# High and low part of the small LoRA weights side by side in one 272-column product, the two sums added by VectorE

### Which function is being tuned?

```python
def _L0_ffn_ref(x, W_base, b_base, W_router, A_stack, B_stack):   # 8 experts, rank 16, top 2
    logits = xf @ W_router.T
    probs = jax.nn.softmax(logits, axis=-1)
    topk_p, topk_i = jax.lax.top_k(probs, TOP_K)
    topk_p = topk_p / jnp.sum(topk_p, axis=-1, keepdims=True)
    combine = jnp.sum(jax.nn.one_hot(topk_i, NUM_EXPERTS, dtype=xf.dtype) * topk_p[..., None], axis=1)
    h = jnp.einsum('nd,erd->ner', xf, A_stack)
    h = h * combine[..., None]
    lora_out = jnp.einsum('ner,eor->no', h, B_stack) * SCALING
    base_out = xf @ W_base.T + b_base
    return base_out + lora_out

x = x + 0.5 * _L0_ffn_ref(_layernorm(x), ...)      # ffn_a
x = x + _L0_attn_ref(_layernorm(x), ...)           # alibi
x = x + 0.5 * _L0_ffn_ref(_layernorm(x), ...)      # ffn_c
x = x + 0.5 * _L1_ffn_ref(_layernorm(x), ...)      # ffn_d
x = x + _L1_attn_ref(_layernorm(x), ...)           # wide
x = x + 0.5 * _L1_ffn_ref(_layernorm(x), ...)      # ffn_f
```

### Which lines change?

The two parts of the A and router weights lie side by side in one tile. Per step of k, high x by both parts is one matmul of 272 columns, and low x by the high part is a second one of 136 columns, added onto the first 136. The sum over the second 136 columns is copied by ACT into a small double buffer, and DVE adds it to the first 136 in PSUM; that addition, and no longer ACT's copy, writes `down` and releases the bank.

```diff
@@ -292,11 +292,13 @@
-        ar_hi, ar_lo = sb("ar_hi", [P, KT, ER + EXPERTS], F32R), sb("ar_lo", [P, KT, ER + EXPERTS], F32R)
+        ar = sb("ar", [P, KT, 2, ER + EXPERTS], F32R)
+        ar_hi, ar_lo = ar[:, :, 0, :], ar[:, :, 1, :]
...
+        down_lo, s_down_lo = sb("down_lo", [P, 2, ER + EXPERTS]), sem("down_lo")
@@ -370,8 +372,12 @@
                     for t in range(half * TB, half * TB + TB):
+                        if t >= 2:
+                            act.wait_ge(s_down, t - 1)
                         act.wait_ge(s_ar, t + 1)
-                        act.activation(down[:, t, :], core.bank(2 + t % 2, ER + EXPERTS), ACT.Copy).then_inc(s_down, 1)
+                        act.activation(down_lo[:, t % 2, :], core.psum[:, (2 + t % 2) * BANK + ER + EXPERTS:
+                                                                       (2 + t % 2) * BANK + 2 * (ER + EXPERTS)],
+                                       ACT.Copy).then_inc(s_down_lo, 1)
@@ -403,6 +409,11 @@
+                def add_parts(t):
+                    dve.wait_ge(s_down_lo, t + 1)
+                    dve.tensor_tensor(down[:, t, :], core.bank(2 + t % 2, ER + EXPERTS), down_lo[:, t % 2, :], ALU.add
+                                      ).then_inc(s_down, 1)
+
@@ -413,10 +424,14 @@
                 norm_apply_dve(dve, norm, SECOND_HALF[0:2])
+                add_parts(0)
                 weights_lo_dve(dve, w, BASE_PARTS[0:2])
                 norm_apply_dve(dve, norm, SECOND_HALF[2:4])
+                add_parts(1)
                 weights_lo_dve(dve, w, BASE_PARTS[2:4])
+                add_parts(2)
                 weights_lo_dve(dve, w, (UP_PART,))
+                add_parts(3)
                 dve.wait_ge(s_const, 3)
                 for half in range(B):
                     tiles = range(half * TB, half * TB + TB)
@@ -424,6 +439,9 @@
                         dve.wait_ge(s_out, TB)
                         for t in FIRST_HALF:
                             moments_tile_dve(dve, ahead, t)
+                    if half == 1:
+                        for t in tiles:
+                            add_parts(t)
                     dve.wait_ge(s_down, TB * (half + 1))
@@ -482,9 +500,12 @@
                         if t >= 2:
                             pe.wait_ge(s_down, t - 1)
                         cols = slice(t * P, (t + 1) * P)
+                        both = core.bank(2 + t % 2, 2 * (ER + EXPERTS))
                         for k in range(KT):
-                            ins = product(pe, core.bank(2 + t % 2, ER + EXPERTS), core.xt_hi[:, k, cols],
-                                          core.xt_lo[:, k, cols], ar_hi[:, k, :], ar_lo[:, k, :], k == 0, k == KT - 1)
+                            pe.matmul(both, core.xt_hi[:, k, cols], ar[:, k, :, :].rearrange("p a c -> p (a c)"),
+                                      start=k == 0, stop=False)
+                            ins = pe.matmul(both[:, 0:ER + EXPERTS], core.xt_lo[:, k, cols], ar_hi[:, k, :],
+                                            start=False, stop=k == KT - 1)
                         ins.then_inc(s_ar, 1)
```

### What does the profiler show before the change?

One profiled execution on the slowest core, in us unless ns is written; L12 is line 12 of the kernel. 1 busy time (PEld: TensorE's weight loads), 2 busy tenths in 40 slices (PEclk: granted clock), 3 DMA queues, 4 the chain that ended last, 5 costly groups with the idle time before them and its releaser, 6 DMA issues. The chain is left out here.

```text
span 1633.2 us, 24954 instructions
## 1 busy us (share of the span) xinstructions
PE 1549.8 (95%) x8874; PEld 1267.6 (78%) x8874; DVE 950.0 (58%) x2457; ACT 648.7 (40%) x1297; POOL 287.4 (18%) x326
## 2 busy tenths in 40 slices
PE   7899987978988999999999999999999999999799
PEld 6675543566867888888888888888888888888687
DVE  6667777466354656556556556565565565655652
ACT  2135665322313444534434434344344343443241
POOL 3203432130210211201202102012021020120120
PEclk9999997989999999999999999999999999999999
DMA  3256664112020101101101011011010010100021
GB/s 97 60 161 169 192 193 125 65 46 84 1 67 25 52 14 39 51 0 51 39 13 51 15 37 51 0 51 39 13 51 24 27 51 1 50 13 1 2 83 52
DMA packets 79319, 88.14 MB, mean 54 GB/s; under 512 B 16328, under 2 KB 49360, under 8 KB 79264
## 3 DMA queue, kind: packets, MB, share of 16 engines
q1 hardware_dynamic: 79264, 87.42, 18.3%
HBM read 68.04 MB, written 19.23 MB: 53 GB/s over the span
## 5 line engine op out<-in xcount | busy, mean ns | idle before, releaser
L900 POOL TENSOR_TENSOR wide_wo_lo<-wide_stage_o,wide_wo_hi 128x1024 fp32r<-128x1024 f32 x16 | 38.3, 2394 | 728.8 <-ACT wide_wo_hi L896 728.8
L57 PE MATMUL psum<-wide_wv_hi,xt_hi 128*128 128x256 f32 x512 | 146.0, 285 | 1.2 <-DVE wide_v_lo L1014 1.2
L739 ACT ACTIVATE wide_probs<-wide_probs,wide_shift 128x128 f32<-128x128 f32 (+3 forms) x256 | 140.8, 553 | 6.3 <-DVE wide_shift L730 6.3
L58 PE MATMUL psum<-wide_wv_lo,xt_hi 128*128 128x256 f32 x512 | 142.9, 279 | 0.0
L59 PE MATMUL psum<-wide_wv_hi,xt_lo 128*128 128x256 f32 x512 | 142.6, 278 | 0.0
L780 ACT ACTIVATE wide_pt_hi<-psum 128x1280 fp32r<-128x1280 f32 x64 | 79.4, 1241 | 149.3 <-PE psum L773 149.3
L1616 DVE CUSTOM_DVE_ANT_0 alibi_scrap<-psum,alibi_mask 128x512 f32<-128x512 f32 (+3 forms) x256 | 111.2, 487 | 33.7 <-PE psum L1774 33.3
L1007 DVE TENSOR_TENSOR x<-psum,x 128x512 f32<-128x512 f32 x128 | 88.1, 688 | 48.5 <-PE psum L59 44.9
L726 DVE CUSTOM_DVE_ANT_0 wide_probs<-psum,wide_mask 128x128 f32<-128x128 f32 (+3 forms) x256 | 110.4, 488 | 0.0
L1014 DVE TENSOR_TENSOR wide_v_lo<-psum,wide_v_hi 128x256 fp32r<-128x256 f32 x128 | 54.2, 423 | 94.3 <-ACT wide_v_hi L982 94.3
L57 PE MATMUL psum<-wide_wo_hi,wide_o_hi 128*128 128x512 f32 x256 | 107.0, 418 | 1.5 <-DVE wide_o_lo L1014 1.5
(11 more groups left out here) (323 smaller groups left out, 3979.6 us busy)
## 6 DMA issues: line engine op xcount, KB each, us to landing
wide_stage_q<-L_attn_wq SPq DMA_DIRECT2D x32, 256.0 KB, 3.1
wide_stage_k<-L_attn_wkv SPq DMA_DIRECT2D x16, 512.0 KB, 3.9
wide_stage_v<-L_attn_wkv SPq DMA_DIRECT2D x16, 512.0 KB, 3.9
wide_stage_o<-L_attn_wo SPq DMA_DIRECT2D x16, 512.0 KB
alibi_ka<-alibi_k_rows SPq DMA_DIRECT2D x32, 200.0 KB
alibi_qa<-alibi_q_rows SPq DMA_DIRECT2D x32, 192.0 KB
alibi_q_rows<-alibi_q_hi SPq DMA_DIRECT2D x16, 256.0 KB, 3.1
alibi_k_rows<-alibi_k_hi SPq DMA_DIRECT2D x16, 256.0 KB, 3.2
```

The lines of the kernel that those rows point to most:

```text
L57: pe.matmul(out, w_hi, x_hi, start=first, stop=False)
L58: pe.matmul(out, w_hi, x_lo, start=False, stop=False)
L739: act.activation(un.probs[:, r, at], un.probs[:, r, at], ACT.Exp, bias=un.shift[:, r, qt:qt + 1], scale=un.scale, accum_out=un.sums[:, r, ...
```

### What were the times without the change?

| | |
|---|---|
| time, median of 3 runs | 1638.9 us (1636.57 to 1639.21) |
| the profiled execution's own time | 1634.95 us |
| its span in the profile | 1633.2 us |
| PE busy | 1549.8 us (95%), 8874 matmuls |
| PEld (weight loads) busy | 1267.6 us (78%) |
| DVE busy | 950.0 us (58%) |
| ACT busy | 648.7 us (40%) |
| POOL busy | 287.4 us (18%) |

### What was expected?

TensorE was taken to bound both LoRA blocks (95% busy overall). Late tiles +1.7, slow clock +2.5 and first half of ffn_a -0.8 sum to +3.4 us: 1642.3 us, range 1636.5 to 1646.0.

### Did it help?

About level: a run takes 0.26% more time than it did.

The changed kernel takes 1640.79 us (median of 17 runs, 1635.63 to 1644.77), the kernel before 1636.66 us (17 runs, 1631.42 to 1639.21). The ratio is 1.0026, with a 95% interval of 1.0015 to 1.0038: slower by 4.1 us. The profiled execution itself took 1643.14 us, that of the kernel before 1634.95 us, so the two traces lie 8.2 us apart, twice as far as the medians.

What follows compares the result with a forecast made beforehand.

Steps and rivals of the forecast that it cites:

- A step of k from 0.33 to 0.23 us: Both LoRA blocks: three 136-column matmuls become two of about 0.12 + 0.11 us; over 2 x 32 steps 6.4 us less TensorE work.
- The third tile waits for the addition behind the moments: Second halves of ffn_a and ffn_c: tile 6 waits for tile 4's addition; tile 7 ends 0.85 us later, twice, +1.7 us.
- The slow clock: Behind the new wait of about 2.3 us, 1.2 GHz level for 3.3 us loses 1.6 us per block: +3.2, weighed to +2.5.
- The first half of ffn_a: First half of ffn_a: 0.8 us gained, as VectorE's weight splits come somewhat earlier.
- The first half of ffn_c: First half of ffn_c: TensorE already waits 1.9 us for VectorE, so time saved only lengthens that wait: 0.

### Why was the prediction right: a late release, and the slow clock behind it?

The forecast was 1642.3 us, slower by 3.4 us than the 1638.9 us known then. Measured were 1640.8 us, slower by 4.1 us than the 1636.7 us of the same comparison (ratio 1.0026). The direction and the main mechanism held; two terms of the sum were mis-sized, both so that the loss was forecast too small.

**The main cause** is that in the second half of both LoRA blocks the PSUM bank of a down product is released by VectorE, and VectorE reaches its additions only behind the moments of four tiles. TensorE stands still for 2.12 us ahead of the third tile, and afterwards runs at the 1.2 GHz level for some microseconds. With the additions put between the moments, and nothing else changed, the kernel took 1631.2 us beside 1635.0 us for the kernel before, 0.2 to 0.3% below it instead of 0.26% above. With the late release alone, and the old narrow matmuls, it took 1641.9 us, 0.43% above.

**A step of k from 0.33 to 0.23 us, 6.4 us of TensorE work saved.** Nearly right. The pair of 272 and 136 columns takes 0.24 us, so the saving is 64 x 0.09 = 5.8 us. It is real time where nothing else holds TensorE: with the additions between the moments each second half was 1.4 us shorter (24.22 and 24.20 us against 25.64 and 25.61).

**The third tile waits for the addition behind the moments, 0.85 us lost net in each block.** Right. The wait was 2.12 us where 2.3 was forecast. With nine discarded matmuls in its place, so that only the lateness was left, each second half was 0.7 us longer than before, 1.4 us in all where 1.7 was forecast.

**The slow clock, at most 1.6 us in each block, weighed down to 2.5 us in all.** The mechanism was right, the size too small for the traced execution. The step that failed was to take the 3.3 us stretch seen behind one earlier wait for the length of every such stretch. After the change ffn_a had 6.8 us at a granted clock of 0.50 and ffn_c 3.4 us; against the kernel with the nine discarded matmuls that cost 2.99 and 1.67 us, 4.7 us in that execution, somewhat more than the waits themselves (2 x 2.12 us). Over many executions it cannot be told from the 2.5 us of the forecast: the ratios of the two kernels differ by 1.0026 - 1.0011 = 0.0015, which is 2.5 us, with overlapping intervals. The mean granted clock was 0.9712 over the 17 runs of the changed kernel and 0.9733 over the 12 of the kernel with the discarded matmuls, which is an estimated 0.0021 x 1640 = 3.4 us. The Trainium skill, in "TensorE: Matmul & The Clock Gate", section "What's actually happening", says that "the default state is throttled, and activity releases the throttle"; the kernel with the discarded matmuls agrees, as TensorE was kept busy with products that nobody reads and the clock stayed at 1.00.

**The first half of ffn_a, 0.8 us gained.** Wrong. The reason given was that VectorE's splits of the weights come somewhat earlier; no row stood for it. In the trace of the kernel before the matmuls ran at half pace until 22.2 us, so it is no measure for this half. In a trace of the same first-half code at full pace from 16 us on, that half ended at 41.36 us; with the wide product at 41.42 us. The gain that was seen, 44.18 to 42.40 us, is that of an earlier clock (full pace from 19.4 us), or cannot be told from it. TensorE saves its 1.4 us there too, but with the wide product in the first halves alone it then waited 1.55 us for VectorE's low part of the base weights, against 0.56 us with the narrow ones, and 0.29 us for the low parts of the next tiles.

**The first half of ffn_c, nothing gained.** Right: 35.93 us with the wide product in the first halves alone, 36.02 and 36.08 us with narrow ones, and TensorE's wait for the low parts 2.95 us. The 38.50 us in the changed kernel's own trace are not shown to be the change's; with the same code in the first half, and only the additions of the second half moved, it was 36.63 us. In the 38.50 us the bias arrived 13.0 us into the block instead of 11.1 us, GpSimd's additions started later by as much, more of VectorE's chain ran beside them, and behind the longer wait the clock was at 0.50 for 6.8 us instead of 3.4 us.

**Added up:** in these traces the second halves lose 3.67 + 2.37 = 6.0 us; the medians differ by 4.1 us. The slow stretches differ from execution to execution, so the traces give the parts and the medians the sum. With 1.4 us for the two waits less the saving, nothing from the first halves, and 2.5 to 3.4 us for the clock, the estimate for many executions is 3.9 to 4.8 us. The forecast of 3.4 us came within 0.7 us of the measured 4.1 us although the gain of 0.8 us was not there, and in the traced execution the same terms come to 1.4 + 4.7 = 6.1 us: that closeness is partly luck.

### What carries over to other kernels?

When an operation that releases a buffer moves to another engine, look at what stands ahead of it in that engine's queue at that time: two additions of 0.3 us, placed behind 2.9 us of work that nobody was waiting for, turned a gain of 0.2 to 0.3% into a loss of 0.26%. Price a new wait of TensorE with the slow clock that may follow it; here that was as much again as the wait itself in the traced execution (4.7 us beside 2 x 2.12 us), and the two together outweighed the saving. Before a gain is read from one trace, compare an untouched stretch in two traces: here the attention block differed by 1.8 us between them, half as much as the whole effect.

### What did the runs show of the hardware?

**A short wait can be followed by the slow clock, but neither whether nor for how long follows from its length.** Among the down products of the second halves, waits of 1.35 us were followed by 3.3 us in one block and by nearly 10 us in the other of the same execution at a granted clock of about 0.5; waits of 2.12 us by 6.8 and 3.4 us. Waits of 0.58 us, which all traces have ahead of the up products of the two blocks, were followed by none. But longer waits elsewhere had none either: 1.55 us ahead of transposes in the first half of ffn_a, and 2.95 us in the first half of ffn_c, both with the wide product in the first halves alone, where a wait of 1.90 us at the same place in the kernel before was followed by 3.4 us. The four waits among the down products cost an estimated 1.7 to 4.9 us each for the clock, the smallest in the changed kernel against the one with nine discarded matmuls in the wait (27.98 - 26.31 us) and the largest in the kernel with the late release alone (31.88 - 25.61 - 1.35 us).

**VectorE's small operations with two inputs in SBUF mostly take five to six times as long beside GpSimd's additions.** In the timeline of the changed kernel, GpSimd adds the bias to x from 351.37 us on for 10.07 us; of the same chain, the first rows below run beside it and the last two run when it is idle:

```profile
351.37 10.07 POOL L366 TENSOR_TENSOR x<-x,ffn_c_half_bias 128x512 f32<-128x512 f32 x8
...
359.02 1.23 DVE L408 TENSOR_TENSOR ffn_c_eq<-ffn_c_eq,ffn_c_rank 128x32 f32<-128x32 f32 x1
360.28 0.19 DVE L409 TENSOR_REDUCE ffn_c_first<-ffn_c_eq 128x4 f32<-128x32 f32 x1
360.50 0.98 DVE L410 TENSOR_TENSOR ffn_c_pick<-ffn_c_eq,ffn_c_first 128x32 f32<-128x32 f32 x1
...
384.05 0.19 DVE L408 TENSOR_TENSOR ffn_c_eq<-ffn_c_eq,ffn_c_rank 128x32 f32<-128x32 f32 x1
384.50 0.19 DVE L410 TENSOR_TENSOR ffn_c_pick<-ffn_c_eq,ffn_c_first 128x32 f32<-128x32 f32 x1
```

The operations with two inputs take 0.98 and 1.23 us beside GpSimd and 0.19 us alone; the reduction with one input takes 0.19 us even beside it. Not every operation is caught: in two of the six traces the first comparison of the chain took 0.19 us while GpSimd was adding. In the first half of ffn_c the chain, up to its first scaling of `down`, was done 1.8 to 2.9 us behind GpSimd in all six traces (361.4 and 363.25 us in the changed kernel, 355.8 and 358.1 us before), though it started between 4.1 and 8.7 us ahead of GpSimd's end. By the Trainium skill, "SBUF — State Buffer", section "Who interferes with whom", an operation of VectorE with two inputs in SBUF contends with an operation of GpSimd that reads SBUF, for a shared pair of ports that is an exclusive lock, and a reduction does not contend; the durations in these rows agree.
